# Unit rows of a mixture of experts brought in as exchanged 32x32 blocks and turned by VectorE instead of TensorE, with a reordered start

## The chip, the cores and the metric

The kernel runs on one core of a Trainium2 chip. The metric is device time in microseconds of one execution: median of three runs before the change 166.57 us (163.71 to 167.58). Engines are named as in the profile: PE (TensorE), DVE (VectorE), ACT (ScalarE), POOL (GpSimd), SP (SyncE, here only an issuer of transfers).

## The reference

Two layers with residuals on x of shape (2, 1024, 128), float32. The first is a diagonal complex recurrence (64 states); the second a mixture of eight experts, two per token, beside a shared expert.

```python
x = x + _L0_attn_ref(_layernorm(x), ...)
    # lam = exp(-exp(nu_log) + 1j*exp(theta_log)); Bu = einsum(x, B) * gamma
    # states = associative_scan over time; y = Re(states @ C^T) + x @ D^T
x = x + _L0_ffn_ref(_layernorm(x), ...)
    # logits = relu(xf @ Wr1 + br1) @ Wr2 + br2        Wr1 128x32, Wr2 32x8
    # tg, ti = top_k(softmax(logits), 2);  tg = softmax(tg / 2)
    # out = silu(xf @ Ws1 + bs1) @ Ws2 + bs2           inner width 512
    # for e in range(8): out += w_e * (silu(xf @ We1[e] + be1[e]) @ We2[e] + be2[e])
```

## The kernel before, in words

The 2048 tokens are 16 tiles of 128 rows, in four groups of four tiles. Nothing is scheduled by a tool: the order of each engine's work is the order of the calls in its block, and semaphores join the engines.

**First part (recurrence and router).** Each group is normalized, turned by PE (`first_turn`), multiplied with B (`inputs`), rotated by tables of cosines and sines, scanned on DVE (`scan`, L659), rotated back (DVE and POOL's `turn_back`) and multiplied with C (`outputs`) onto x times D (`direct`). ACT makes the two short sine vectors (L501, L502) after the sums and squares of group 1 (`sums(1)`, `squares(1)`); DVE and POOL multiply them out to 512 columns (L631 to L633, L373, L374). DVE also multiplies C by signs (`cw`, L638, L639). Then comes the second normalization (`rstd2_of`, `normalize2`), the second turn, and the router: one 32-row product per group (L1026), Relu on ACT (L455), and four products with an extra row of ones for the bias (L1038). `choose` takes the top two, `rank` and `put` give each token's row in a table sorted by expert, and POOL stores each tile's rows there with indirect transfers (`spread_x`, L419), eight a group, 32 in all. In between PE runs the shared expert in pieces (`shared_1`, `shared_2`), with ACT's `shared_silu`.

**Second part (39 units).** A unit is 128 rows of the sorted table `sorted_rows` that all belong to one expert; a row has 128 values, the expert and the address of its result (130 words, 520 bytes). SP reads the units' row numbers from a small table into registers, in three segments (units 0 to 8, 9 to 16, 17 to 38), each once its groups are stored, and issues one transfer a unit into `xg` (L300), up to eight ahead: for unit u it waits until DVE has used unit u-8 (`dest_made`). Ahead of the last segment SP also stores eight blocks of padding (L292) and waits until they have landed. Per unit PE transposes the rows (`turn_x`, L1169), ACT copies the result to SBUF (`take_x` of ACT, L558), PE does the four products up (L1184), ACT four Silu (L546), PE four products down (L1195); the order on PE is turn_x(u+1), up(u), down(u-1). DVE computes the result's address (`take_x` of DVE, L904), adds the bias and hands the result on (`take_y`, L912), and copies the expert's weights for unit u+2 into a ring of three (L899). POOL scatters the result by address (L425).

**End.** After unit 30's issue SP waits for the first 24 results and issues their return loads (`load_results`, L279); the third load stands behind unit 38's issue, and the last two (L311) wait for the last scatters. ACT and DVE weigh and add between units (`WEIGH_AT`, `ADD_AT`), SP stores the output (L307, L313, L316).

The loop that issues the unit transfers is this:

```python
for u in range(START_OF[s], START_OF[s] + n_units):
    if u >= AHEAD:
        sp.wait_ge(dest_made, u - AHEAD + 1)
    sp.dma_start(xg[:, u % AHEAD, :], xs_dram[bass.ds(rows[u - START_OF[s]], P), :]).then_inc(gathered[u % AHEAD], 16)
    if u == DONE[0] + AHEAD - 2:
        load_results(0)
        load_results(1)
```

Of the kernel before, what the change touches and what calls it, by code (L numbers as in the profile page):

```python
# [21 lines left out]
ALU = mybir.AluOpType  # L22
# [3 lines left out]
P = 128  # L26
TILES = 16
GROUPS = 4
# [15 lines left out]
ROW = C + 2  # L44
CAP = TOKENS + P
# [26 lines left out]
def seq_moe_kernel(nc, x, prm, bt, ct, dt, wr1, br1, wr2, shw, bs2, exw, be2, out):  # L72
# [4 lines left out]
    with ExitStack() as ctx:  # L77
# [3 lines left out]
        def sem(name):  # L81
# [27 lines left out]
        br1_s = sb("br1_s", [R, 1])  # L109
        wr2_s = sb("wr2_s", [R + 1, E])  # L110
# [35 lines left out]
        h1 = sb("h1", [R + 1, TOKENS])  # L146
# [41 lines left out]
        xg = sb("xg", [P, AHEAD, ROW])  # L188
# [24 lines left out]
        cst, powed, sined, angled, tabled, sin_made = (sem(n) for n in ("cst", "powed", "sined", "angled", "tabled", "sin_made"))  # L213
# [17 lines left out]
        turned_x, xgt_made, dest_made, s1_done, h_made, s2_done, ys_made, w_set = (  # L231
            sem(n) for n in ("turned_x", "xgt_made", "dest_made", "s1_done", "h_made", "s2_done", "ys_made", "w_set"))
# [22 lines left out]
        def _(sp):  # L255
# [9 lines left out]
            sp.dma_start(wr2_s[:], wr2).then_inc(ld_r, 16)  # L265
            sp.dma_start(bs2_s[:], bs2.broadcast_to([P, C])).then_inc(ld_sh, 16)
# [52 lines left out]
        def _(pool):  # L319
# [38 lines left out]
            def rstd2_of(g):  # L358
# [7 lines left out]
            rstd_from_sums(1)  # L366
# [7 lines left out]
            pool.tensor_tensor(grid[1], cs, fc, ALU.mult).then_inc(sin_made, 1)  # L374
            pool.memset(swap[:], 0.0).then_inc(cst, 1)
# [5 lines left out]
                               pattern=[[-1, P]], channel_multiplier=1).then_inc(cst, 1)  # L381
            rstd_from_sums(2)
# [57 lines left out]
        def _(act):  # L440
# [10 lines left out]
            def take_router(g):  # L451
                act.wait_ge(h1_done, g + 1)
                if g == 0:
                    act.wait_ge(ld_r, 48)
                act.activation(h1[0:R, toks(g)], RH[0:R, :], ACT.Relu, bias=br1_s[:]).then_inc(h1_made, 1)  # L455
# [41 lines left out]
            squares(1)  # L497
# [25 lines left out]
            normalize2(2)  # L523
            take_t2(2)
            normalize2(3)
            take_router(2)
            take_t2(3)
            shared_silu(2)
            take_router(3)
            for n in range(3, 10):  # L530
                shared_silu(n)
# [28 lines left out]
            take_x(0)  # L560
            take_x(1)
            for u in range(UNITS):
                unit(u, u)
                if u + 2 < UNITS:
                    take_x(u + 2)
# [8 lines left out]
        def _(v):  # L574
# [27 lines left out]
            v.memset(h1[R:R + 1, :], 1.0).then_inc(zeroed, 1)  # L602
# [3 lines left out]
            v.memset(sign[NS:P, :], -1.0)  # L606
# [642 lines left out]
```

## Time and profile before

| | us |
|---|---|
| three runs, median (lowest to highest) | 166.57 (163.71 to 167.58) |
| the profiled execution, its own time | 165.22 |
| its span in the trace | 163.5 |
| PE busy in the span | 146.2 (89%) |
| DVE, POOL, ACT busy | 119.7, 109.8, 100.6 |
| first up product of a unit to last down product | about 77 to 154 |

The span leaves out 1.7 us of the execution's own time. A busy PE is not PE at its peak, since matmuls overlap. Transfers issued by SP are not counted as busy time of an engine; they stand in the timeline under SPq, with the time that SP needed to issue them. In the transfer rows, q1 is the queue of SP and q0 that of POOL; a packet is one piece that one of 16 DMA engines moved, and the 4-byte counts that tell of a landing are packets too.

### The profile page before, as it was taken

Reading aid. Unit: us, or ns where it says so; the run is one execution under the profiler, and the core shown is the slowest. Engines: PE = TensorE matmul, PEld = TensorE weight load, DVE = VectorE, ACT = ScalarE, POOL = GpSimd, SP = SyncE. Lnnn points to the kernel's source line nnn. Section 1 sums busy time; section 2 is a strip of 40 time slices with the busy share of each in tenths; the row PEclk is TensorE's granted clock in tenths of the full one; section 3 lists DMA queues with packets and bytes.
Section 4 is the critical chain, followed back from the end, with each engine's and each line's share of the span. In section 5 each row is a group of like instructions: output and inputs, shape, how many; then the busy total and the mean of one; then the engine's idle time right before and its main releaser. Section 6 shows DMA issues by size and latency. Waiting matters only on the chain.

```text
span 163.5 us, 3538 instructions
## 1 busy us (share of the span) xinstructions
PE 146.2 (89%) x1074; PEld 121.1 (74%) x1074; DVE 119.7 (73%) x402; ACT 100.6 (62%) x326; POOL 109.8 (67%) x130
## 2 busy tenths in 40 slices
PE   6759689899889799988999999999999989999950
PEld 2335568486545577757998999999999979999840
DVE  5979999989847678988599556666656665898342
ACT  3479966554476133334966777777776767988401
POOL 5565999741777777777877778767676765675700
PEclk9987999999999999999999999999999999999997
DMA  3979960300001111441332324442210392145334
GB/s 103 243 232 413 415 243 4 115 1 0 16 33 52 52 49 65 107 125 49 98 81 61 109 83 134 99 112 80 69 48 32 85 336 66 38 162 164 113 80 131
DMA packets 19519, 18.39 MB, mean 112 GB/s; under 512 B 2620, under 2 KB 17212, under 8 KB 19500
## 3 DMA queue, kind: packets, MB, share of 16 engines
q1 hardware_dynamic: 17228, 13.47, 27.4%
q0 software_dynamic: 2272, 4.69, 8.3%
q8 instruction: 9, 0.15, 0.4%
q14 instruction: 10, 0.08, 0.2%
HBM read 11.42 MB, written 6.73 MB: 111 GB/s over the span
## 4 chain that ended last, share of the span: by engine, by line
PE 52%; DVE 23%; DMA 11%; ACT 5%; issue 3%; POOL 1%; SPq 1%; DVEq 1%; ACTq 0%; POOLq 0%
PE bank L1184 17%; PE bank L1195 16%; DMA xg<-sorted_rows 4%; PE bank L1016 3%; PE bank L1056 3%; DMA y_rows<-zs,dest_u 3%; DMA xs<-in_x 2%; DVE wring L899 2%; PE bank L995 2%; PE bank L1073 2%; PE bank L1169 2%; DMA tt<-y_rows 2%; PE bank L1026 1%; PE bank L976 1%; PE bank L1007 1%
## 5 line engine op out<-in xcount | busy, mean ns | idle before, releaser
L425 POOL DMA_INDIRECT y_rows<-zs,dest_u x39 | 48.9, 1254 | 20.4 <-DVE zs L912 18.5
L546 ACT ACTIVATE he<-bank,wring 128x128 f32<-128x128 f32 x156 | 44.5, 370 | 7.0 <-PE bank L1184 6.8
L1184 PE MATMUL bank<-xgt,wring 128*128 128x128 f32 x312 | 41.6, 277 | 0.2
L1195 PE MATMUL bank<-wring,he 128*128 128x128 f32 x312 | 41.3, 275 | 0.4 <-DVE zs L912 0.4
L419 POOL DMA_INDIRECT sorted_rows<-xr,pos_u x32 | 32.4, 1013 | 9.5 <-issue 9.5
L1184 PEld LDWEIGHTS bank<-xgt,wring 128*128 128x128 f32 x312 | 37.9, 192 | 1.0 <-DVE wring L899 0.9
L1195 PEld LDWEIGHTS bank<-wring,he 128*128 128x128 f32 x312 | 38.0, 192 | 0.6 <-DVE zs L912 0.6
L899 DVE COPY wring<-exw_s 128x1156 f32 x39 | 30.1, 774 | 6.0 <-DVE zs L912 2.1
L912 DVE TENSOR_TENSOR zs<-bank,wring 128x128 f32<-128x128 f32 x39 | 11.4, 291 | 17.7 <-PE bank L1195 17.6
L1073 PEld LDWEIGHTS bank<-shw_s,hs 128*128 128x128 f32 x128 | 16.0, 192 | 4.3 <-issue 4.1
L462 ACT ACTIVATE hs<-bank,shw_s 128x512 f32<-128x512 f32 x16 | 10.7, 680 | 11.6 <-PE bank L1056 11.6
L558 ACT COPY xgt<-bank 128x128 f32<-128x128 f32 x39 | 10.4, 266 | 11.8 <-PE bank L1169 11.7
L1056 PE MATMUL bank<-xn2t,shw_s 128*128 128x512 f32 x32 | 16.8, 606 | 0.6 <-ACT hs L462 0.6
L1073 PE MATMUL bank<-shw_s,hs 128*128 128x128 f32 x128 | 16.6, 277 | 0.0
L1169 PE MATMUL bank<-ident,xg 128*128 128x128 f32 x39 | 10.7, 275 | 1.6 <-DMA xg<-sorted_rows 1.1
L995 PE MATMUL bank<-xnt,bt_s 128*128 128x512 f32 x16 | 9.0, 681 | 1.7 <-ACT xnt L445 1.6
L553 ACT ACTIVATE tt<-tt,wk 128x128 f32<-128x128 f32 x16 | 5.6, 398 | 7.0 <-DMA tt<-y_rows 7.0
L1016 PEld LDWEIGHTS bank<-cw,tt 128*128 128x128 f32 x64 | 7.5, 192 | 2.2 <-issue 2.2
L904 DVE SCALAR_TENSOR_TENSOR dest_u<-xg,who 128x1 uint32<-128x1 f32 x39 | 8.3, 212 | 0.4 <-PE bank L1169 0.3
L492 ACT ACTIVATE xr<-x,shift,rstd 128x128 f32<-128x128 f32 x16 | 6.6, 482 | 3.1 <-POOL shift L363 2.9
L1016 PE MATMUL bank<-cw,tt 128*128 128x128 f32 x64 | 8.1, 280 | 0.0
L976 PEld LDWEIGHTS bank<-ident,xr 128*128 128x128 f32 x32 | 3.9, 150 | 5.3 <-issue 4.6
(184 smaller groups left out, 196.4 us busy)
## 6 DMA issues: line engine op xcount, KB each, us to landing
exw_s<-in_exw SPq DMA_DIRECT2D x1, 4112.0 KB, 16.6
xg<-sorted_rows SPq DMA_DIRECT2D x39, 65.0 KB
tt<-y_rows SPq DMA_DIRECT2D x3, 512.0 KB, 4.2
xs<-in_x SPq DMA_DIRECT2D x4, 256.0 KB, 4.2
out_x<-xs SPq DMA_DIRECT2D x3, 256.0 KB, 2.4
y_rows<-zs,dest_u POOLq DMA_INDIRECT x39, 2.4
sorted_rows<-pad_rows SPq DMA_DIRECT2D x8, 65.0 KB, 2.3
shw_s<-in_shw SPq DMA_DIRECT2D x1, 514.0 KB, 5.2
```

The source lines that it names most:

```text
L419: pool.indirect_dma_start(xs_dram, bass.IndirectOffsetOnAxis(pos_u[:, g, j:j + 1], 0), xr[:, TG * g + j % TG, :], None).then_inc(spread[g] ...
L425: pool.indirect_dma_start(y_dram, bass.IndirectOffsetOnAxis(dest_u[:, u:u + 1], 0), ys[:, b, :], None).then_inc(scattered[b], 16)
L546: act.activation(he[:, b, c, :], HU[b][c // 2][:, c % 2 * P:c % 2 * P + P], ACT.Silu, bias=wring[:, b, OB1 + c:OB1 + c + 1]).then_inc(h_ma ...
L899: v.tensor_copy(wring[:, b, :], exw_s[:, bass.ds(off, WCOLS)]).then_inc(w_set, 1)
L912: v.tensor_tensor(ys[:, b, :], YB[:, 0:C], wring[:, u % RING, OB2:], ALU.add).then_inc(ys_made, 1)
L995: pe.matmul(HB[n][:], bt_s[:, n, :], xnt[:, toks(g)], start=True, stop=True).then_inc(bu_done, 1)
L1016: ins = pe.matmul(y_part(g, i), part[:, g, i * P:i * P + P], cw[:, n, :], start=False, stop=(n == 1 and i == TG - 1))
L1056: ins = pe.matmul(HB[n % 2][:], shw_s[:, c * P:c * P + P], xn2t[:, toks(g)], start=True, stop=True)
L1073: ins = pe.matmul(SB[g][:, i * C:i * C + C], hs[:, g % 2, c, i * P:i * P + P], shw_s[:, OW2 + c * C:OW2 + c * C + C], start=(c == 0), stop ...
L1169: pe.transpose(TB[:, 0:P], xg[:, u % AHEAD, 0:C], ident[:]).then_inc(turned_x, 1)
L1184: ins = pe.matmul(HU[b][c // 2][:, c % 2 * P:c % 2 * P + P], wring[:, b, c * P:c * P + P], xgt[:, b, :], start=True, stop=True)
L1195: ins = pe.matmul(YB[:, 0:C], he[:, b, c, :], wring[:, b, OW2 + c * C:OW2 + c * C + C], start=(c == 0), stop=(c == IC - 1))
```

## The change

Each unit's rows come in by five transfers instead of one. Four of them bring one block column each: 32 columns of the 128 rows go to 32 partitions, with row block m of the column placed at columns 32m. A fifth brings the two extra words of each row. DVE then transposes each 32x32 block in place on its own, which gives the whole transpose. PE's `turn_x` and ACT's `take_x` are gone. The router's first product is made in four column blocks so that its Relu is one 128x128 operation, and its second is one product with a block-diagonal matrix, with the bias added by a product with a row of ones. ACT's sines come before `squares(1)`; POOL makes the sine products ahead of `rstd_from_sums(1)` and multiplies C by the signs; pieces of the shared expert are moved in PE's and ACT's order.

```diff
+BLOCK = 32
+LOADS = C // BLOCK + 1
-        xg = sb("xg", [P, AHEAD, ROW])
+        xg = sb("xg", [P, AHEAD, C])
+        xw = sb("xw", [P, AHEAD, ROW - C])
@@ SP
+            sp.dma_start(br2_s[:], br2).then_inc(ld_r, 16)
+            def load_rows(u, at):
+                b = u % AHEAD
+                blocks = xs_dram[bass.ds(at, P), 0:C].rearrange("(m i) (n j) -> n i m j", i=BLOCK, j=BLOCK)
+                for n in range(C // BLOCK):
+                    into = xg[n * BLOCK:(n + 1) * BLOCK, b, :].rearrange("i (m j) -> i m j", j=BLOCK)
+                    sp.dma_start(into, blocks[n]).then_inc(gathered[b], 16)
+                sp.dma_start(xw[:, b, :], xs_dram[bass.ds(at, P), C:]).then_inc(gathered[b], 16)
-                    sp.dma_start(xg[:, u % AHEAD, :], xs_dram[bass.ds(rows[u - START_OF[s]], P), :]).then_inc(gathered[u % AHEAD], 16)
+                    load_rows(u, rows[u - START_OF[s]])
@@ POOL
             rstd_of_first()
-            rstd_from_sums(1)
...
             pool.tensor_tensor(grid[1], cs, fc, ALU.mult).then_inc(sin_made, 1)
+            rstd_from_sums(1)
...
+            pool.wait_ge(zeroed, 3)
+            pool.wait_ge(ld_c, 32)
+            pool.tensor_scalar(cw[:, 0, :], ct_s[:, 0, :], sign[:], None, ALU.mult).then_inc(cw_made, 1)
+            pool.tensor_scalar(cw[:, 1, :], ct_s[:, 1, :], -1.0, None, ALU.mult).then_inc(cw_made, 1)
@@ ACT
-                act.activation(h1[0:R, toks(g)], RH[0:R, :], ACT.Relu, bias=br1_s[:]).then_inc(h1_made, 1)
+                act.activation(h1[:, g, :], RH[:, 0:P], ACT.Relu, bias=br1_s[:]).then_inc(h1_made, 1)
             sums(1)
-            squares(1)
             act.wait_ge(angled, 1)
             act.wait_ge(cst, 4)
             act.activation(turns[:, 1, :], angs[:, 2, :], ACT.Sin).then_inc(sined, 1)
             act.activation(turns[:, 0, :], angs[:, 3, :], ACT.Sin, bias=half_pi[:], scale=-1.0).then_inc(sined, 1)
+            squares(1)
             take_t1(0)
+            sums(2)
             normalize(1)
-            sums(2)
+            squares(2)
             take_t1(1)
-            squares(2)
...
-            def take_x(u):
-                act.wait_ge(turned_x, u + 1)
-                act.copy(xgt[:, u % RING, :], TB[:, 0:P]).then_inc(xgt_made, 1)
@@ DVE
-            v.memset(h1[R:R + 1, :], 1.0).then_inc(zeroed, 1)
+            v.memset(one_row[:], 1.0).then_inc(zeroed, 1)
...
-            v.wait_ge(ld_c, 32)
-            v.tensor_scalar(cw[:, 0, :], ct_s[:, 0, :], sign[:], None, ALU.mult).then_inc(tabled, 1)
-            v.tensor_scalar(cw[:, 1, :], ct_s[:, 1, :], -1.0, None, ALU.mult).then_inc(tabled, 1)
...
             def take_x(u):
-                v.wait_ge(turned_x, u + 1)
-                row = xg[:, u % AHEAD, :]
-                v.scalar_tensor_tensor(dest_u[:, u:u + 1], row[:, C:C + 1], who[:, u:u + 1], row[:, C + 1:C + 2],
+                b = u % AHEAD
+                v.wait_ge(gathered[b], 16 * LOADS * (u // AHEAD + 1))
+                if u >= RING:
+                    v.wait_ge(s1_done, 2 * (u - RING + 1))
+                v.transpose(xgt[:, u % RING, :], xg[:, b, :]).then_inc(xgt_made, 1)
+                v.scalar_tensor_tensor(dest_u[:, u:u + 1], xw[:, b, 0:1], who[:, u:u + 1], xw[:, b, 1:2],
                                        ALU.not_equal, ALU.add).then_inc(dest_made, 1)
...
             take_x(0)
+            take_x(1)
             for u in range(UNITS):
-                if u + 1 < UNITS:
-                    take_x(u + 1)
+                if u + 2 < UNITS:
+                    take_x(u + 2)
                 if u:
                     take_y(u - 1)
@@ PE
-                pe.matmul(RH[0:R, :], wr1_s[:], xn2t[:, toks(g)], start=True, stop=True).then_inc(h1_done, 1)
+                for i in range(TG):
+                    ins = pe.matmul(RH[R * i:R * i + R, 0:P], wr1_s[:], xn2t[:, GT * g + i * P:GT * g + i * P + P],
+                                    start=True, stop=True)
+                ins.then_inc(h1_done, 1)
...
+                of = LB[g][:, TG * g * E:TG * (g + 1) * E]
+                pe.matmul(of, one_row[:], br2_s[:], start=True, stop=False)
                 pe.wait_ge(h1_made, g + 1)
-                for i in range(TG * g, TG * g + TG):
-                    ins = pe.matmul(LB[g][:, i * E:i * E + E], h1[:, i * P:i * P + P], wr2_s[:], start=True, stop=True)
-                ins.then_inc(lg_done, 1)
+                pe.matmul(of, h1[:, g, :], wr2_s[:], start=False, stop=True).then_inc(lg_done, 1)
...
-            turn_x(0)
             for u in range(UNITS):
-                if u + 1 < UNITS:
-                    turn_x(u + 1)
                 up(u)
                 if u:
                     down(u - 1)
```

On PE, `shared_1(3)` and `shared_1(4)` now stand between `shared_1(2)` and `router(2)`, `shared_2(0)` begins before `second_turn(3)`, and `rank(2)` and `rank(3)` stand some pieces later among the shared pieces.

## Rows read from the trace of the kernel before

**Rows 1.** The page's chain that ended last, shares of the span by engine.
```profile
PE 52%; DVE 23%; DMA 11%; ACT 5%; issue 3%; POOL 1%; SPq 1%; DVEq 1%; ACTq 0%; POOLq 0%
```

**Rows 2.** Timeline of one unit on PE, transpose, up and down: start us, us, engine, line, operation.
```profile
118.78 0.27 PE L1169 MATMUL bank<-ident,xg 128*128 128x128 f32 x1
118.89 1.06 PE L1184 MATMUL bank<-xgt,wring 128*128 128x128 f32 x8
...
119.78 1.06 PE L1195 MATMUL bank<-wring,he 128*128 128x128 f32 x8
```

**Rows 3.** Groups by line: count, busy us, mean ns of one, idle before.
```profile
L546 ACT ACTIVATE he<-bank,wring 128x128 f32<-128x128 f32 x156 | 44.5, 370 | 7.0 <-PE bank L1184 6.8
L899 DVE COPY wring<-exw_s 128x1156 f32 x39 | 30.1, 774 | 6.0 <-DVE zs L912 2.1
L912 DVE TENSOR_TENSOR zs<-bank,wring 128x128 f32<-128x128 f32 x39 | 11.4, 291 | 17.7 <-PE bank L1195 17.6
```

**Rows 4.** SP's issues of the unit transfers: ns of each instruction, min/median/max.
```profile
L300 SPq FUSED_REGOPS  x39: 37/37/48, 66.0 to 134.0; - x39
L300 SPq MOVE xg<-sorted_rows x39: 29/29/38, 66.1 to 134.1; - x39
L300 SPq DMA_DIRECT2D xg<-sorted_rows x39: 332/333/1446, 66.1 to 134.2; - x39
```

**Rows 5.** SP's timeline: units 0 to 7, units 16 and 17, the padding between, units 31 to 38.
```profile
66.13 4.00 SPq L300 DMA_DIRECT2D xg<-sorted_rows  x8
...
92.43 0.33 SPq L300 DMA_DIRECT2D xg<-sorted_rows  x1
...
95.77 4.06 SPq L292 DMA_DIRECT2D sorted_rows<-pad_rows  x8
103.00 15.89 SPq L300 DMA_DIRECT2D xg<-sorted_rows  x14
128.03 1.05 SPq L279 DMA_DIRECT2D tt<-y_rows  x2
129.29 5.23 SPq L300 DMA_DIRECT2D xg<-sorted_rows  x8
```

**Rows 6.** What SP waited for: us in total, times, longest.
```profile
SPq L300 <- DVE dest_u L904: 25.9, 14, 7.0
```

**Rows 7.** Issues with fixed addresses: 32 partitions of one word, 4x128 rows, 8x128 rows.
```profile
L264 SPq DMA_DIRECT2D br_s<-in_br x1: 429/429/429, 5.3 to 5.3; - x1
L258 SPq DMA_DIRECT2D xs<-in_x x4: 419/470/507, 1.3 to 3.3; - x4
L270 SPq DMA_DIRECT2D exw_s<-in_exw x1: 673/673/673, 7.6 to 7.6; - x1
```

**Rows 8.** Queues in 104 to 108 and in 118.7 to 127.9 us: packets, MB, share of 16 engines.
```profile
q1 hardware_dynamic: 1002, 0.46, 52.2%
...
q0 software_dynamic: 160, 0.33, 10.3%
```

**Rows 9.** POOL's timeline: the second row store and the sixteenth.
```profile
45.88 1.04 POOL L419 DMA_INDIRECT sorted_rows<-xr,pos_u  x1 [0.15 <-issue]
63.63 0.96 POOL L419 DMA_INDIRECT sorted_rows<-xr,pos_u  x1 [0.30 <-issue]
```

**Rows 10.** The start: what ends before the squares and follows them on ACT, sign work on DVE.
```profile
7.62 0.20 ACT L472 ACTIVATE nmean<-xsum 128x4 f32<-128x4 f32 x1
9.41 0.23 ACT L501 ACTIVATE turns<-angs 128x49 f32<-128x49 f32 x1
13.79 0.29 DVE L638 TENSOR_SCALAR cw<-ct_s,sign 128x128 f32<-128x128 f32 x1
```

**Rows 11.** The router's second product, by line.
```profile
L1038 PE MATMUL bank<-wr_s,h 33*128 33x8 f32 x32 | 4.2, 255 | 0.0
```

**Rows 12.** The end: bias of unit 38 on DVE, and the last stores; then the return loads.
```profile
153.97 0.29 DVE L912 TENSOR_TENSOR zs<-bank,wring 128x128 f32<-128x128 f32 x1 [0.65 <-PE bank L1195]
...
tt<-y_rows SPq DMA_DIRECT2D x3, 512.0 KB, 4.2
```

More of the change, by code:

```diff
@@ L69, with seq_moe_kernel @@
 assert sum(n for _, n, _ in SEGMENTS) == UNITS
-def seq_moe_kernel(nc, x, prm, bt, ct, dt, wr1, br1, wr2, shw, bs2, exw, be2, out):
+def seq_moe_kernel(nc, x, prm, bt, ct, dt, wr1, br1, wr2, br2, shw, bs2, exw, be2, out):
     xs_dram = nc.dram_tensor("sorted_rows", [E * CAP + SPARE * P, ROW], F32, kind="Internal").ap()
@@ L108, in seq_moe_kernel @@
         wr1_s = sb("wr1_s", [P, R])
-        br1_s = sb("br1_s", [R, 1])
-        wr2_s = sb("wr2_s", [R + 1, E])
+        br1_s = sb("br1_s", [TG * R, 1])
+        wr2_s = sb("wr2_s", [TG * R, TG * E])
+        br2_s = sb("br2_s", [1, TG * E])
+        one_row = sb("one_row", [1, P])
         shw_s = sb("shw_s", [P, OB2])
@@ L145, in seq_moe_kernel @@
         ys = zs[:, 0:K, :].rearrange("p g (b c) -> p (g b) c", c=C)
-        h1 = sb("h1", [R + 1, TOKENS])
+        h1 = sb("h1", [TG * R, GROUPS, P])
         ranked = sb("ranked", [P, TILES, E])
@@ L212, in seq_moe_kernel @@
         zeroed = sem("zeroed")
-        cst, powed, sined, angled, tabled, sin_made = (sem(n) for n in ("cst", "powed", "sined", "angled", "tabled", "sin_made"))
+        cst, powed, sined, angled, tabled, sin_made, cw_made = (sem(n) for n in ("cst", "powed", "sined", "angled", "tabled", "sin_made", "cw_made"))
         act_steps, pool_steps, squared = (sem(n) for n in ("act_steps", "pool_steps", "squared"))
@@ L230, in seq_moe_kernel @@
         scattered = [sem(f"scattered{b}") for b in range(RESULTS)]
-        turned_x, xgt_made, dest_made, s1_done, h_made, s2_done, ys_made, w_set = (
-            sem(n) for n in ("turned_x", "xgt_made", "dest_made", "s1_done", "h_made", "s2_done", "ys_made", "w_set"))
+        xgt_made, dest_made, s1_done, h_made, s2_done, ys_made, w_set = (
+            sem(n) for n in ("xgt_made", "dest_made", "s1_done", "h_made", "s2_done", "ys_made", "w_set"))
         ld_y = [sem(f"ld_y{g}") for g in range(GROUPS - 1)]
@@ L523, in _ @@
             normalize2(2)
+            shared_silu(2)
             take_t2(2)
+            shared_silu(3)
             normalize2(3)
@@ L527, in _ @@
             take_t2(3)
-            shared_silu(2)
+            shared_silu(4)
             take_router(3)
-            for n in range(3, 10):
+            for n in range(5, 10):
                 shared_silu(n)
@@ L605, in _ @@
             v.memset(sign[0:NS, :], 1.0)
-            v.memset(sign[NS:P, :], -1.0)
+            v.memset(sign[NS:P, :], -1.0).then_inc(zeroed, 1)
             v.wait_ge(ld_x[0], 16)
@@ L1011, in outputs @@
                 if g == 0:
-                    pe.wait_ge(tabled, 2)
+                    pe.wait_ge(cw_made, 2)
                 for n, (part, made) in enumerate(((t1, u1_made), (t2, u2_made))):
@@ L1138, in _ @@
             shared_1(2)
+            shared_1(3)
             second_turn(2)
+            shared_1(4)
             router(2)
-            shared_1(3)
             rank(1)
+            shared_2(0, range(1))
             second_turn(3)
             logits(2)
+            shared_1(5)
             router(3)
-            shared_1(4)
+            shared_2(0, range(1, 2))
             logits(3)
-            shared_2(0, range(1))
-            shared_1(5)
-            rank(2)
-            shared_2(0, range(1, 2))
             shared_1(6)
@@ L1154, in _ @@
             shared_1(7)
-            rank(3)
-            shared_2(0, range(3, TG))
-            for g in (1, 2):
-                for i in range(TG):
-                    shared_1(IC * (g + 1) + i)
-                    shared_2(g, range(i, i + 1))
-            def turn_x(u):
-                pe.wait_ge(gathered[u % AHEAD], 16 * (u // AHEAD + 1))
-                if u:
-                    pe.wait_ge(xgt_made, u)
-                else:
-                    pe.wait_ge(padded_at, 1)
-                pe.transpose(TB[:, 0:P], xg[:, u % AHEAD, 0:C], ident[:]).then_inc(turned_x, 1)
+            shared_2(0, range(3, TG))
+            shared_1(8)
+            shared_2(1, range(1))
+            rank(2)
+            shared_1(9)
+            shared_2(1, range(1, 2))
+            shared_1(10)
+            rank(3)
+            shared_2(1, range(2, 3))
+            shared_1(11)
+            shared_2(1, range(3, TG))
+            for i in range(TG):
+                shared_1(3 * IC + i)
+                shared_2(2, range(i, i + 1))
             def up(u):
@@ L1220, in down @@
         return w.reshape(IC, P, C).transpose(1, 0, 2).reshape(P, IC * C)
+    blocks = np.zeros((TG * R, TG * E), np.float32)
+    for i in range(TG):
+        blocks[R * i:R * i + R, E * i:E * i + E] = a["ffn_Wr2"]
     arrays = {
@@ L1230 @@
         "wr1": a["ffn_Wr1"],
-        "br1": a["ffn_br1"][:, None],
-        "wr2": np.concatenate([a["ffn_Wr2"], a["ffn_br2"][None]]),
+        "br1": np.tile(a["ffn_br1"], TG)[:, None],
+        "wr2": blocks,
+        "br2": np.tile(a["ffn_br2"], TG)[None],
         "shw": np.concatenate([a["ffn_Ws1"], down(a["ffn_Ws2"]), a["ffn_bs1"].reshape(IC, P).T], 1),
```

10 lines of the change are left out of this document (3 added, 7 removed).

## Prediction

> **What bounds the kernel now.** I read the chain of waits first: PE holds 52% of it [rows 1], and by its lines the long stretch from 77 to 154 us is the products up and down of the units. The timeline of one unit [rows 2] shows why: the transpose starts 0.11 us before the first product up, the products up start 0.89 us before those down, and those down take 0.89 us again. A unit costs PE 0.11 + 0.89 + 0.89 = 1.89 us, back to back. DVE and ACT keep up beside it [rows 3]. Then I read SP, which the busy times leave out. It issues one transfer a unit and is idle between: it waited 25.9 us for DVE to free a buffer [rows 6]. What an issue costs when nothing holds it shows in the first eight: first start to last end 4.00 us [rows 5], so (4.00 - 0.33) / 7 = 0.52 us from one to the next. The eight of the padding give (4.06 - 0.33) / 7 = 0.53 [rows 5], although they need no address arithmetic but a move. The instructions seen in one issue sum to 0.037 + 0.029 + 0.333 = 0.40 us [rows 4].
>
> **The change, part by part.**
>
> *PE's transpose goes.* 39 x 0.11 = 4.3 us off PE [rows 2]. ACT's copy goes with it, which was beside PE's work. This is a gain only as long as PE is what the units wait for.
>
> *DVE's transpose comes.* No row shows one. The nearest are 128x128 operations on DVE, 0.29 us [rows 3]; below, nothing; above, the 128x1156 copy, 0.77 us [rows 3]. I take 0.29. With copy and bias DVE does 0.77 + 0.29 + 0.29, and with the one-column address operation (at most another 0.29) up to 1.64 us a unit, under PE's 1.78. In the sum it costs nothing, since the units will be further apart than that.
>
> *Five transfers a unit instead of one.* This is the step that decides. 39 x 5 = 195 issues stand on SP in a row, 156 more than now, and at 0.52 us these are 81 us more against an idle time of 25.9 [rows 5, 6]. The number of rows in a transfer does not make its issue cheaper: 32 partitions of a single word took 0.43 us where four times 128 rows took 0.47 [rows 7]. For the 32x4x32 shape from a register address there is no row. From below it costs the instructions alone, 0.40 [rows 4]; from above, 0.52 plus what the slowest four-tile load took over the one-word load, 0.507 - 0.429 = 0.08, so 0.60 [rows 5, 7]; the 0.67 of the eight-expert load [rows 7] would make it 0.76 as a far end. I take 0.52, the same SP, loop and register addresses. A unit then needs 5 x 0.52 = 2.6 us of SP against 1.78 us of PE.
>
> *When SP starts and what else it does there.* The first issue stands at 66.1 [rows 5], since all 16 stores of the first two groups must have landed, and POOL issues these one after another, the second at 45.88 and the sixteenth at 63.63 [rows 9]. That POOL sequence is what the early changes can move. The sines can start once the negated means are there, at 7.8 instead of 9.4 [rows 10], and DVE loses the sign products, 0.3 to 0.4 us of its start [rows 10]: 1.6 + 0.3 at most, and as the cosine table then waits for `normalize(0)` on DVE I take 1.5 us in all. The router's second product is 8 instructions a group now, 4.2 / 4 = 1.05 us [rows 11], and becomes 4 of the same kind, 0.5 us less; the Relu on a quarter of the columns gives some 0.3. Of this about 0.5 us lies ahead of POOL's stores. I take 2.0 us, between 0 and 3. The work put on POOL (two sign products, the sine products ahead of `rstd_from_sums(1)`) delays the normalization of group 1 by about 1 us; its products are needed only when DVE comes to `turn(1)`, behind the first group's whole rotation and scan, so it costs nothing; without that cover, 1 us. The bias load on SP puts 0.47 us [rows 7] ahead of shared weights that are used 20 us later. The moved shared pieces fill PE before the units, which then wait for their rows anyway: nothing. Start of SP: 66.1 - 2.0 = 64.1.
>
> SP's other work in between stays: from the end of unit 16's issue to the first padding 95.77 - 92.76 = 3.0; padding 4.2; its landing 103.0 - 99.8 = 3.2; the return loads 129.29 - 128.03 = 1.3; slower issues behind them 5.23 - 4.00 = 1.2 [rows 5]; the reading of the second segment's registers, bounded by the third's, 1.0. Together 13.9. Today all of it is hidden, as SP runs eight units ahead; from about unit 9 on it will not be ahead.
>
> *Behind the last issue.* `take_x(u+2)` stands ahead of `take_y(u-1)` on DVE, so DVE hands PE nothing back while it waits for a gather. The third return load stands behind unit 38's issue: 0.4 to issue and 4.2 to land [rows 12]. ACT weighs two tiles (0.7, at the 0.37 of an ACT operation on 128x128 [rows 3]), makes unit 37 (four Silu, which overlap a little, 1.1), weighs two (0.7), makes unit 38 (1.1); then the last product and the bias (0.4). That is 8.6 us. From the start of unit 38's bias to the end of the span it is 163.5 - 154.0 = 9.5 [rows 12]. Together 18.1.
>
> **Sum.** 64.1 + 195 x 0.52 + 13.9 + 18.1 = 197.5 for the span, plus the 1.7 that the execution's own time (165.22) has over its span: 199.2 us, or 97.8 + 195 times the issue cost. That profiled execution lies 1.3 us under the median of the runs shown (166.57), so I keep 199. What keeps the time at 165.2 is an issue of 0.35 us; at 0.40 it is 176, at 0.60 215.
>
> **A rule against the sum.** Rows show an issue at 0.52 us each on SP [rows 5]. The Trainium skill ("DMA: Bandwidth & Descriptors", section "Issuing engines are not separate DMA queues") says that the sequencer's time to initiate a DMA is usually small relative to the DMA itself. Here an issue is not small against 1.78 us of PE per unit once there are five; by the rule SP would drop out of the sum, which is the first rival.
>
> **Rivals.**
>
> *The gathers keep up (faster).* If issues with constant offsets from one register follow each other much closer, PE stays the bound. Then 4.3 us go with the transposes, 2.0 at the start, 0.5 with the two transposes and copies ahead of unit 0, and about 0.8 comes back as a longer wait at unit 31 behind the return loads: 165.2 - 6.0 = 159. It decides below an issue cost of (159 - 97.8) / 195 = 0.31 us. Against it: every issue in the trace, of whatever shape, took 0.33 or more without the gap behind it [rows 4, 7]. For it: nothing but the missing row. 8%.
>
> *No change measured.* The same with issues near 0.35, where the loss on SP eats the gain: 165. 2%.
>
> *The DMA engines bind (slower still).* A unit becomes 512 pieces of 128 bytes, 128 of 8 bytes and 80 counts, 720 packets. From 104 to 108 us, 1002 packets took 52.2% of 16 engines, 33 ns each, mostly rows of 520 bytes [rows 8]; the scatters took 10.3% of 9.2 us for five, 3.0 engine-us each [rows 8]. At 33 ns a unit needs 720 x 0.033 / 16 = 1.5 us, with the scatter 1.7: under SP's 2.6. At twice the price per packet it would be 3.0 + 0.2 = 3.2, and 39 x 3.2 = 125 in place of 101: 223 us. Small packets should be cheaper than rows of 520 bytes, not dearer. 7%. The Trainium skill (the same page, "Specifications") says that below 512 bytes a DMA does read-modify-write, which would be such a dearer price.
>
> **How the numbers follow.** SP's issues bind: 83%, 199 us, by itself 176 to 215. Faster by over 2% has the first rival, 8%; within 2% (about what runs of this kernel can tell from no change) 2%; slower 83 + 7 = 90%. The range 176 to 218 leaves out both cases of the other sign (10%), most of the DMA case (5%) and a tail of the likeliest (5%).
>
> **What would show it.** SP's timeline should have 195 issues about 0.52 us apart, with hardly a wait for `dest_u`; units on PE about 2.6 us apart after the first ten, and PE and DVE idle for xg; a gap of 7 to 11 us between units 16 and 17; the last issue near 179. DVE's transpose should take about 0.3 us and wait for the gathers, the 16 DMA engines stay under 70% busy. The forecast is wrong if issues of one unit follow each other at under 0.35 us, or if DMA engines are full while SP waits.

## The result, and the profile after

The changed kernel took 202.51 us (median; 201.04 to 203.25) against 165.22 (163.71 to 167.58) for the kernel before, timed in turn on one chip: ratio 1.2333, interval 1.2272 to 1.2395. It is slower by 23%. The profiled execution took 202.9 us, with a span of 201.2 at a mean granted clock of 0.93. Ratios here leave out executions that ran at a lower granted clock and over 1.5% longer (in no_moved seven of twelve, the traced one among them), so a plain median can lie above what its ratio says.

The page first: busy time by engine, the granted clock in slices, the DMA queue that SP fills, the chain of waits by engine, and one group of instructions.

```profile
PE 152.1 (76%) x1043; PEld 124.6 (62%) x1043; DVE 125.0 (62%) x439; ACT 89.4 (44%) x287; POOL 115.8 (58%) x132
...
PEclk9999999999999699999999975799999966999579
...
q1 hardware_dynamic: 39890, 13.49, 27.5%
...
SPq 44%; issue 16%; PE 13%; POOL 11%; DMA 6%; DVE 5%; ACT 3%; DVEq 0%; ACTq 0%
...
L916 DVE STREAM_TRANSPOSE xgt<-xg 128x128 f32<-128x128 f32 x39 | 12.1, 309 | 40.4 <-DMA xw<-sorted_rows 39.4
```

No engine is full. The chain that was 52% PE [rows 1] is now 44% SP's queue, and its 16% of "issue", time in which the profile shows nothing waited for, fits the pauses between SP's issues: some 0.17 us, 195 times, are 33 us. DVE's transpose takes 0.309 us, and DVE is idle 39.4 us ahead of it, waiting for gathered rows, while the transfers that bring these rows fill 27.5% of the DMA engines. What is slow is neither the data nor its use but the issuing.

SP's timeline (start, duration of a run of issues, their number):

```profile
64.22 1.89 SPq L293 DMA_DIRECT2D xg<-sorted_rows  x4
66.29 0.36 SPq L294 DMA_DIRECT2D xw<-sorted_rows  x1
66.84 1.82 SPq L293 DMA_DIRECT2D xg<-sorted_rows  x4
68.84 1.21 SPq L294 DMA_DIRECT2D xw<-sorted_rows  x1
...
78.33 1.82 SPq L293 DMA_DIRECT2D xg<-sorted_rows  x4
...
80.86 1.83 SPq L293 DMA_DIRECT2D xg<-sorted_rows  x4
...
110.47 0.35 SPq L294 DMA_DIRECT2D xw<-sorted_rows  x1
113.58 4.08 SPq L307 DMA_DIRECT2D sorted_rows<-pad_rows  x8
119.68 1.89 SPq L293 DMA_DIRECT2D xg<-sorted_rows  x4
...
158.18 3.55 SPq L293 DMA_DIRECT2D xg<-sorted_rows  x4
...
179.98 0.35 SPq L294 DMA_DIRECT2D xw<-sorted_rows  x1
180.64 0.39 SPq L285 DMA_DIRECT2D tt<-y_rows  x1
```

From 78.33 to 80.86 one unit passes: 2.53 us, 0.506 an issue. The start of SP (64.22), the padding in the middle and the last issue (end 180.33) are all there. What is missing is the wait that SP had before, 25.9 us for `dest_made` [rows 6]. These are the two longest of SP's waits now (us in total, times, longest); among all of them none is for DVE's release of a row buffer:

```profile
SPq L300 <- DVE row_i L816: 20.2, 1, 20.2
SPq L279 <- POOL pad_rows L428: 19.9, 1, 19.9
...
```

PE's timeline (start, duration, and in brackets the idle time before and its releaser), at the gap between the segments, in the steady stretch, and at the end:

```profile
124.09 2.08 PE L1211 MATMUL bank<-wring,he 128*128 128x128 f32 x8 [9.13 <-DVE zs L925]
...
142.79 1.16 PE L1211 MATMUL bank<-wring,he 128*128 128x128 f32 x8 [0.35 <-DVE zs L925]
...
186.90 2.05 PE L1211 MATMUL bank<-wring,he 128*128 128x128 f32 x8 [2.44 <-ACT he L567]
189.33 2.08 PE L1211 MATMUL bank<-wring,he 128*128 128x128 f32 x8 [0.38 <-DVE zs L925]
191.20 4.80 PE L1091 MATMUL bank<-shw_s,hs 128*128 128x128 f32 x32
```

"DVE zs" as releaser means that DVE came late, and DVE came late because its next `take_x` stood ahead waiting for rows. The same groups of eight take 1.06 to 1.16 us or 2.05 to 2.08: behind these two idle stretches, of 9.13 and 2.44 us, PE works at the lower of its two clock levels, 1.2 in place of 2.4 GHz. A window of the end (start and end, us, busy time of each engine, granted clock, DMA share, GB/s) says the same, with a granted clock of 0.64:

```profile
186.90:196.00 9.10, 8.71 (x48) 8.22 (x48) 1.37 (x4) 2.81 (x11) 3.13 (x3) 0.64 0.20 56
```

The span adds up as 64.2 to SP's first gather issue, 195 x 0.506 = 98.7 of issues, 17.4 of SP's other time up to the end of the last gather issue at 180.3, and 20.9 behind it: 201.2.

### The profile page after: what moved, and what is told of

It is laid out like the page before. It is cut to its first block, busy times and chain, and to the rows that moved or that the text cites. A ratio compares the mean times of both kernels' runs of the same rounds, so it can differ in the third digit from the quotient of the medians.

```text
span 201.2 us, 3940 instructions
## 1 busy us (share of the span) xinstructions
PE 152.1 (76%) x1043; PEld 124.6 (62%) x1043; DVE 125.0 (62%) x439; ACT 89.4 (44%) x287; POOL 115.8 (58%) x132
## 3 DMA queue, kind: packets, MB, share of 16 engines
q1 hardware_dynamic: 39890, 13.49, 27.5%
## 4 chain that ended last, share of the span: by engine, by line
SPq 44%; issue 16%; PE 13%; POOL 11%; DMA 6%; DVE 5%; ACT 3%; DVEq 0%; ACTq 0%
SPq L293 31%; SPq L294 9%; POOL sorted_rows L438 7%; PE bank L1009 3%; PE bank L1030 3%; DMA tt<-y_rows 3%; PE bank L1091 2%; PE bank L1211 2%; PE bank L1021 1%; SPq L307 1%; DMA xs<-in_x 1%; DMA sorted_rows<-xr,pos_u 1%; DMA sorted_rows<-pad_rows 1%; POOL rstd L376 1%; SPq L300 1%
## 5 line engine op out<-in xcount | busy, mean ns | idle before, releaser
L444 POOL DMA_INDIRECT y_rows<-zs,dest_u x39 | 53.1, 1361 | 55.4 <-DVE zs L925 53.8
L1211 PE MATMUL bank<-wring,he 128*128 128x128 f32 x312 | 48.2, 302 | 29.1 <-DVE zs L925 26.7
L1211 PEld LDWEIGHTS bank<-wring,he 128*128 128x128 f32 x312 | 41.9, 209 | 34.1 <-DVE zs L925 34.0
L1200 PE MATMUL bank<-xgt,wring 128*128 128x128 f32 x312 | 43.3, 284 | 2.3 <-DVE wring L908 1.2
L1200 PEld LDWEIGHTS bank<-xgt,wring 128*128 128x128 f32 x312 | 39.4, 199 | 3.3 <-DVE wring L908 2.0
L916 DVE STREAM_TRANSPOSE xgt<-xg 128x128 f32<-128x128 f32 x39 | 12.1, 309 | 40.4 <-DMA xw<-sorted_rows 39.4
L1091 PEld LDWEIGHTS bank<-shw_s,hs 128*128 128x128 f32 x128 | 18.0, 212 | 5.1 <-issue 4.3
L1091 PE MATMUL bank<-shw_s,hs 128*128 128x128 f32 x128 | 18.4, 296 | 0.0
L1074 PEld LDWEIGHTS bank<-xn2t,shw_s 128*128 128x128 f32 x32 | 5.1, 198 | 5.0 <-ACT hs L481 4.5
L990 PE MATMUL bank<-ident,xr 128*128 128x128 f32 x32 | 5.0, 278 | 4.1 <-DVE xr L610 1.7
```

The costliest lines, as they stand in the source:

```text
L444: pool.indirect_dma_start(y_dram, bass.IndirectOffsetOnAxis(dest_u[:, u:u + 1], 0), ys[:, b, :], None).then_inc(scattered[b], 16)
L1074: ins = pe.matmul(HB[n % 2][:], shw_s[:, c * P:c * P + P], xn2t[:, toks(g)], start=True, stop=True)
L1091: ins = pe.matmul(SB[g][:, i * C:i * C + C], hs[:, g % 2, c, i * P:i * P + P], shw_s[:, OW2 + c * C:OW2 + c * C + C], start=(c == 0), stop ...
L1200: ins = pe.matmul(HU[b][c // 2][:, c % 2 * P:c % 2 * P + P], wring[:, b, c * P:c * P + P], xgt[:, b, :], start=True, stop=True)
L1211: ins = pe.matmul(YB[:, 0:C], he[:, b, c, :], wring[:, b, OW2 + c * C:OW2 + c * C + C], start=(c == 0), stop=(c == IC - 1))
```

## The experiments

Twelve kernels ran. The question of the first four: is it the number of issues, the size of the packets, or the transpose on DVE, and what are the early parts worth? The cuts of code below show the lines that decide and shorten some; the counts that the waits expect, and the buffers, change with them and are left out.

**split5: the issues alone.** The kernel before, with PE's transpose, each unit's rows brought in as four transfers of 32 rows and a fifth of two words a row that nothing reads. No exchanged blocks, no transpose on DVE.

```diff
-  sp.dma_start(xg[:, u % AHEAD, :], xs_dram[bass.ds(rows[..], P), :])
+  for r0, r1 in ((0, 32), (32, 64), (64, 96), (96, 128)):
+      sp.dma_start(xg[r0:r1, u % AHEAD, :], xs_dram[bass.ds(rows_at + r0, r1 - r0), :])
+  sp.dma_start(xw[:, u % AHEAD, :], xs_dram[bass.ds(rows_at, P), C:])
```

> The kernel before with nothing changed but the number of transfers: a unit's 128 ordinary rows of 520 bytes come in as four transfers of 32 rows, and a fifth loads the two extra words into a tile that nobody reads. PE still transposes. If the number of issues on SP is the cause (195 at 0.51 to 0.52 us), the time is about that of the changed kernel plus the 2 us that its early parts gained: 202 to 206 us, with units 2.5 to 2.6 us apart. If the small packets of 128 bytes or the DVE's transpose are the cause, this kernel has neither and stays at 164 to 168 us.

Measured 206.9 us, ratio 1.2628 (1.2564 to 1.2691). Its SP timeline:

```profile
80.86 1.85 SPq L303 DMA_DIRECT2D xg<-sorted_rows  x4
...
83.43 1.85 SPq L303 DMA_DIRECT2D xg<-sorted_rows  x4
```

A unit takes 83.43 - 80.86 = 2.57 us of SP. With whole 520-byte rows and PE's transpose the kernel is as slow as the changed one, in fact 4 us slower (0.9 us above the expected range): the number of issues accounts for the loss, without the small packets and without DVE's transpose.

**split3 and split4: the slope.** The same with three transfers (32, 32 and 64 rows) and with four of 32 rows, and no fifth.

```diff
-  for r0, r1 in ((0, 32), (32, 64), (64, 96), (96, 128)):
+  for r0, r1 in ((0, 32), (32, 64), (64, 128)):             # split3
-  sp.dma_start(xw[:, u % AHEAD, :], ...)                    # split3 and split4
```

> The kernel before with a unit's rows in three ordinary transfers (32, 32 and 64 rows). By the issue theory SP needs 3 x 0.52 = 1.56 us a unit, less than PE's 1.89, but it also has 13.9 us of other work in the stretch and starts only at 66: 97.8 + 117 x 0.51 = 157 for SP, under PE's 165, so no change, 164 to 167 us. If every transfer delays the units by itself (landing, DMA engines), it is a quarter to half of the way to the five-transfer kernel's 207: 178 to 186.

> The kernel before with four transfers a unit, 156 issues. Issue theory: from the five-transfer kernel's 206.9 take 39 x 0.51 = 20: 187 us, units 2.05 us apart. A cost per packet would hardly move from the kernel before, as the packets are the same 128 rows: 165.

Measured 174.18 us for three (ratio 1.0515, 1.045 to 1.058) and 183.26 for four (1.1109, 1.1039 to 1.118). The expectation for three was wrong, by its price of an issue and by the 2.0 us of start that these kernels lack; that for four was 3.7 us too high. SP's timeline of split3, and all its issues of unit rows (ns of each instruction, min/median/max):

```profile
137.14 15.01 SPq L302 DMA_DIRECT2D xg<-sorted_rows  x24
...
L302 SPq DMA_DIRECT2D xg<-sorted_rows x117: 315/436/1295, 66.4 to 151.7; - x117
```

and of split4:

```profile
146.16 17.22 SPq L302 DMA_DIRECT2D xg<-sorted_rows  x32
...
L302 SPq DMA_DIRECT2D xg<-sorted_rows x156: 315/316/1515, 66.3 to 163.1; - x156
```

In split3 the 24 issues in a row are (15.01 - 0.4) / 23 = 0.63 us apart on average, in split4 (17.22 - 0.32) / 31 = 0.545. With the prediction's other terms, 97.8 plus 2.0 for the start, 117 x 0.63 makes 173.5 and 156 x 0.545 makes 184.8; both lie within 2 us of what was measured. For split5 the same sum, with 2.57 / 5 = 0.514, makes 200.0, which is 6.9 too little, much as for the changed kernel (below): with five issues a unit the other terms grow too. So one, three, four and five issues a unit gave 165, 174, 183 and 207 us.

The averages hide two things. The 0.545 of split4 contains a few slow issues; most units take 2.03 us, 0.508 an issue, the same price as in the changed kernel. In split3 most units take 1.80 us, 0.60 an issue, because two of the three cost more: the median of the issuing instruction is 0.475 us for 64 rows, 0.436 for the 32 rows behind it and 0.316 for the other 32, where it was 0.333 for all 128 rows in one [rows 4]. So it is not the number of rows alone, and what it is stays open. And 1.80 us is less than PE's 1.89: in split3 SP keeps up from unit to unit, but it no longer runs far enough ahead to hide its gap between units 16 and 17, and PE waits 4.41 us for rows there. That the sum comes out for three is in part luck, since behind the last issue 21.3 us pass and not 18.1.

**two_issues: the blocks without the issues.** The changed kernel with the same packets of 128 bytes, brought in by one transfer for all four column blocks and one for the two words. The exchange of the blocks is left out (all four blocks exchanged in one transfer was not tried), and the output is not the reference's.

```diff
-LOADS = C // BLOCK + 1
+LOADS = 2
-  for n in range(C // BLOCK):
-      sp.dma_start(xg[n * BLOCK:(n + 1) * BLOCK, b, :]..., blocks[n])
+  sp.dma_start(xg[:, b, :, 0:BLOCK], xs_dram[bass.ds(at, P), 0:C].rearrange("p (m j) -> p m j", j=BLOCK))
```

> The changed kernel with the same packets in fewer issues: one transfer brings 128 rows in pieces of 128 bytes (512 packets, kept apart by a gap of two words at the destination), a second one the 8-byte words. The exchange of the blocks is left out, so the experts compute on rows whose 32x32 blocks stand in the wrong place; the work of every engine is otherwise that of the changed kernel. If issues are the cause: 78 of them, 1.0 us a unit, PE binds again at about 1.78 us a unit, and the time is 157 to 161 us. If small packets, or DVE's transpose ahead of the handing back, are the cause, it stays near 202 us, or between.

Measured 163.81 us, ratio 1.0002 (0.9973 to 1.0031). The whole loss is gone with three issues fewer a unit and with 128-byte packets and DVE's transpose kept, so neither of those two causes it. The gain that was expected did not come, though. PE's timeline, behind one line of the kernel before:

```profile
76.94 1.12 PE L1184 MATMUL bank<-xgt,wring 128*128 128x128 f32 x8
```

```profile
67.49 2.07 PE L1072 MATMUL bank<-xn2t,shw_s 128*128 128x512 f32 x2 [4.29 <-ACT hs L479]
...
77.46 2.02 PE L1198 MATMUL bank<-xgt,wring 128*128 128x128 f32 x16 [1.09 <-DVE xgt L914]
...
89.56 1.16 PE L1198 MATMUL bank<-xgt,wring 128*128 128x128 f32 x8 [0.61 <-DVE wring L906]
...
98.60 1.06 PE L1198 MATMUL bank<-xgt,wring 128*128 128x128 f32 x8
...
100.39 1.06 PE L1198 MATMUL bank<-xgt,wring 128*128 128x128 f32 x8
```

In mid-stream a unit takes 100.39 - 98.60 = 1.79 us instead of 1.89: the transpose is saved. But the first product up starts at 77.46 instead of 76.94 (the line of the kernel before), PE waits for DVE in the first units, and at 67.49 it stands behind a new stall of 4.29 us and works at half clock after it. That stall led to the second set of experiments.

**gather_only and early_only: the change in two halves.** gather_only is the kernel before with the unit part of the change alone (five transfers, DVE's transpose); early_only is the changed kernel with PE's transpose and one transfer a unit put back.

```diff
 # gather_only, in SP's loop of the kernel before
-  sp.dma_start(xg[:, u % AHEAD, :], xs_dram[bass.ds(rows[u - START_OF[s]], P), :])
+  load_rows(u, rows[u - START_OF[s]])
 # early_only, in SP's loop of the changed kernel
-  load_rows(u, rows[u - START_OF[s]])
+  sp.dma_start(xg[:, u % AHEAD, :], xs_dram[bass.ds(rows[u - START_OF[s]], P), :])
```

> The kernel before with only the unit part of the change: five transfers a unit, DVE's transpose, no turn_x on PE. By the sum 202.5 + 2.0 = 204 to 205 us. If the early and moved parts are worth nothing, 202.5; if the slowdown came from them, near 160.

> The changed kernel with the unit part undone: one transfer a unit, PE's transpose and ACT's copy back, the early parts (sines first, sine products first and sign products on POOL, router in column blocks, moved shared pieces) kept. By the sum 165.2 - 2.0 = 163 us, 1 to 2% under the kernel before; if SP's start is hidden by the shared pieces ahead of unit 0, the same as before within 0.5%.

gather_only took 203.08 us (ratio 1.2355, 1.2286 to 1.2423), 1 us under its expected range, and early_only 164.43 (1.0007, 0.997 to 1.0045), the second of the two cases expected. The unit part is the whole loss. The early part is worth about 0.5 us under it, less than the two intervals can tell from nothing, and nothing where PE bounds. gather_only's SP timeline ends its gathers with

```profile
182.61 0.35 SPq L291 DMA_DIRECT2D xw<-sorted_rows  x1
```

SP started at 66.26 there, 2.0 us after the changed kernel's 64.22, and ended 2.6 us after it (182.96 against 180.33). So SP did carry the early gain to its last issue; it was lost behind it, where gather_only needs 18.7 us and the changed kernel 20.9.

In early_only the rows come earlier, but PE does not:

```profile
67.59 2.08 PE L1067 MATMUL bank<-xn2t,shw_s 128*128 128x512 f32 x2 [4.29 <-ACT hs L471]
...
77.93 1.12 PE L1202 MATMUL bank<-xgt,wring 128*128 128x128 f32 x8
```

```profile
66.65 0.31 ACT L544 ACTIVATE rising<-gates 128x128 f32<-128x128 f32 x1 [8.29 <-DVE gates L876]
66.86 1.25 ACT L471 ACTIVATE hs<-bank,shw_s 128x512 f32<-128x512 f32 x2
```

The second fence is ACT's timeline. ACT's Tanh of the gate weights waits 8.29 us for DVE; the shared Silu behind it in order are late, and PE's next shared piece waits for them. With the shared pieces moved ahead PE runs out of work there; in the kernel before, PE had 0.55 us of such a wait. early_only's first product up starts at 77.93, 1.0 us later than before, although SP starts 1.7 us earlier (64.43).

**no_moved: the moved pieces taken back.** early_only with the shared pieces in the order of before.

```diff
-            shared_silu(2)
-            shared_silu(3)
-            shared_silu(4)
+            shared_silu(2)          # ahead of the Tanh; 3 to 9 behind it, as before
-            shared_1(3) ... shared_1(4) ... shared_2(0, range(1)) ... shared_1(5) ...
+            the calls of the kernel before, in its order
```

> The kernel of early_only with the shared pieces in the order of before on PE and ACT; sines first and router in column blocks kept. Theory: early_only lost its 2 us because the moved pieces reach ACT's Tanh, which waits for DVE's gates, 4.3 us early: PE idles, and its granted clock halves behind that. Without the moved pieces that idle is about 2 us or less and the clock stays, so 163.5 us against 164.4. Rival: the moved pieces are neutral and the start of the units hangs on DVE alone: 164.4 as early_only.

Median 165.18 us (162.13 to 167.22), ratio 0.9935 (0.9889 to 0.998), about 1.1 us faster than before. The spread is wide. In the traced execution (165.16 us) PE stood at a granted clock of 0.61 from 40.0 to 57.6 us, and the units start no earlier than in early_only:

```profile
78.01 1.12 PE L1193 MATMUL bank<-xgt,wring 128*128 128x128 f32 x8
```

So the times hint that moving the pieces takes back about 1 us that the rest of the early part brings, but the interval just touches that of early_only, and no trace shows it. What is shown is the stall itself.

**gates_early and freed: what the early part lacked.** gates_early issues DVE's gate differences right behind the last choice, so that the first Tanh no longer waits. freed moves also what follows it: DVE's other gate operations go one by one between units 7 and 15, and ACT's second Tanh behind unit 14.

```diff
+            weights_of_gates()        # DVE, behind choose(3)     (gates_early)
-            weights_of_choice()       # DVE, ahead of the units   (freed)
+                weights_of_choice(u - 7)
+                if u == 14:           # ACT, in its loop over the units
+                    act.activation(wtmp[:, 1, :], wtmp[:, 0, :], ACT.Tanh, scale=0.25)
```

> The kernel of early_only with one DVE operation moved: the gates that ACT's first Tanh waits for are made right behind choose(3) instead of behind the last table. Theory: PE's 4.3 us of idle at 63 us and the half clock behind it go, but ACT's second Tanh, which stands ahead of the Silu of the last four shared pieces, still waits for DVE until 71.8, so the first unit starts as before: 163.5 to 164.5. Rival: the first wait was all of it, 4 us earlier: 160 to 161.

> As gates_early, and the rest of the gate weights is done between units 7 and 15 (DVE's steps one a unit, ACT's second Tanh behind unit 14). Nothing that ACT does for the shared pieces waits for DVE then. Theory: the shared pieces end and the first unit starts about 4 us earlier, a little of which is lost to POOL, whose row stores end at 86 us as before: 160.5 to 161.5 us, faster than both kernels. Rival: DVE's own work ahead of unit 0 sets the start: 163 to 164.

gates_early: 165.82 us, ratio 1.0095 (1.0059 to 1.0132), slower than both cases of the expectation. ACT's timeline and PE's show the first wait gone and the stall handed on:

```profile
60.38 0.31 ACT L544 ACTIVATE rising<-gates 128x128 f32<-128x128 f32 x1 [2.25 <-DVE gates L843]
...
71.27 0.22 ACT L548 ACTIVATE wtmp<-wtmp 128x16 f32<-128x16 f32 x1 [8.37 <-DVE wtmp L888]
```

```profile
72.11 2.08 PE L1067 MATMUL bank<-xn2t,shw_s 128*128 128x512 f32 x2 [5.54 <-ACT hs L471]
```

The first Tanh starts 6.3 us earlier, and the second, behind it on ACT, waits 8.37 us for DVE instead. freed removes both: **158.86 us, ratio 0.9677 (0.9625 to 0.9729)**, faster than both kernels and than expected, with one transfer a unit and PE's transpose. Its PE timeline:

```profile
70.86 1.11 PE L1210 MATMUL bank<-xgt,wring 128*128 128x128 f32 x8
```

The first product up starts at 70.86 instead of 76.94, 6.1 us earlier; from there to the end of the span are 86.1 us (157.0 - 70.86), before 86.6 (163.5 - 76.94). Freeing the gates in the kernel before, without the early part, was not tried. It could hardly have given this: from 57.60 to 76.08 us, where its units begin, PE is busy 17.93 of 18.48 us, so there is about half a microsecond to win. The rest has to come from PE having done more of the shared expert before that stretch, which the early and moved parts bring. They pay once nothing in order stands in front of them.

**two_issues_freed: DVE's transpose at its best.** freed with the two transfers and DVE's transpose of two_issues (exchange left out).

```diff
+LOADS = 2
-  pe.transpose(TB[:, 0:P], xg[:, u % AHEAD, 0:C], ident[:])
+  v.transpose(xgt[:, u % RING, :].rearrange("p (m j) -> p m j", j=BLOCK), xg[:, b, :, 0:BLOCK])
```

> The kernel of two_issues (the blocks' exchange left out, so that the experts compute on wrongly placed blocks) with the same freeing of ACT and DVE: what DVE's transpose would be worth if it cost two issues a unit. Theory: two_issues had its 0.11 us a unit in the middle (1.79 a unit) but started half a microsecond later than the kernel before; with that freed, 159.5 to 160.5 us. If DVE, which has one operation a unit more here, binds in the first units, no better than freed: 161 to 162.

Measured 161.66 us, ratio 0.9838 (0.9781 to 0.9895): slower than freed by 2.8. PE's timeline:

```profile
73.54 2.02 PE L1206 MATMUL bank<-xgt,wring 128*128 128x128 f32 x16 [3.44 <-DVE xgt L926]
```

PE has nothing to do for 3.44 us, since DVE, still busy ahead of the units in its own order, is now the one who must turn the first rows: PE starts 2.7 us later (73.54 against 70.86). The 39 x 0.10 = 3.9 us of transposes would more than bring that back, but only 1.6 do: from the first product up to the end are 84.6 us (158.1 - 73.54) against 86.1. The gain of each unit is spent again in longer distances between units: units 3 to 6, where PE waits for DVE's copy of the weights, start 2.2 to 2.5 us behind the one before (2.0 to 2.3 in freed), unit 31 2.75 (1.90), the last five 1.94 to 2.02 (1.79 to 1.90). The traced executions, 159.98 and 158.74 us, lie 1.2 apart and the medians 2.8; the traces do not show the rest.

**warm_pe and warm_tail: the half clock at the end.** Dummy products on zeros in the changed kernel: in warm_pe three in every unit, behind the products down of the unit before; in warm_tail only in the last four units, ahead of those products, two each for units 35 to 37 and ten for the last.

```diff
+                for _ in range(3):    # warm_tail: only u >= UNITS - 4, 2 each and 10 for the last
+                    pe.matmul(TB[:], zeros[:, 0:P], zeros[:], start=True, stop=True)
```

> The changed kernel with three products of zeros (bf16, 512 columns, into a bank that nobody reads) behind each unit's down on PE, so that PE idles less while it waits for rows. Theory: the tail of the changed kernel was 20.9 us from the last issue to the end against my 18.1 because PE's granted clock stood at half in it (0.93 over the span); with PE kept busy the clock stays up, SP's issues stay as they are, and the time falls by 2 to 3 us to 199.5 to 200.5. Rival: the clock in the tail costs nothing that the return load does not hide: 202.5, or longer by what the extra products cost.

> The changed kernel with products of zeros only behind the up products of the last four units (two of 0.21 us each, ten behind the last), where PE has nothing to do. In the changed kernel PE idled 2.44 us before unit 37's down, and then its granted clock was 0.64 in the mean from 186.9 to 196.0: the two down groups took 2.05 and 2.08 us, against 1.06 at full clock. Theory: the clock costs the tail about 2 us, so 200 to 201 us. Rival: the tail hangs on the return loads and the clock is hidden: 202.5.

warm_pe took 203.92 us (1.2396, 1.2333 to 1.2458): its own products left PE, at 2.43 us a unit, some three units behind SP at the end, so that 20.4 us lie behind the last gather issue, and SP's issues ended 2.7 us later in that execution (183.05). It tells nothing of what the clock costs. warm_tail took 202.72 (1.2309, 1.2233 to 1.2386), no less than the changed kernel. In its trace the clock is up:

```profile
188.76 1.05 PE L1211 MATMUL bank<-wring,he 128*128 128x128 f32 x8
190.20 1.16 PE L1211 MATMUL bank<-wring,he 128*128 128x128 f32 x8 [0.38 <-DVE zs L925]
191.20 3.74 PE L1091 MATMUL bank<-shw_s,hs 128*128 128x128 f32 x32
```

Here 19.2 us lie behind the last gather issue instead of 20.9, while SP's issues ended 1.3 us later in that execution (181.6 against 180.3), which leaves 0.4 us between the two traced spans. So the rows put the half clock of the end at 1.7 us, and the times did not confirm it. Part of what PE gains is hidden again: at 197.37 us DVE now waits 0.53 us for the last return load, where in the changed kernel it went through behind PE's last shared piece.

## Why the prediction was right

- *Five transfers a unit instead of one*, the step that decides: right. 0.506 us an issue against 0.52, 98.7 us against 101.4; split5 shows it without blocks and without DVE's transpose, and two_issues shows the loss gone with the issues. The rule of the Trainium skill ("DMA: Bandwidth & Descriptors", section "Issuing engines are not separate DMA queues") that initiating a DMA is usually small relative to it would have given the first rival; here five issues are 2.53 us of SP for each unit of 1.79 us of PE (two_issues), and the measurement decides.
- *When SP starts*: 64.2 against 64.1, right; gather_only, without the early part, starts at 66.26 and early_only at 64.43.
- *SP's other work in between*: mis-sized, 17.4 against 13.9. Its parts missed both ways. The gap between units 16 and 17 adds 8.7 us and not 10.4, mostly because the padding landed in 2.0 us and not 3.2; the return loads, the slower issues behind them and the registers add 4.0 against 3.5. What the sum did not have at all are slower issues elsewhere, 4.7 us: the fifth of unit 1, at 68.84, took 1.21 us instead of 0.35, the fifth of unit 15 1.33, and eight other units lost 0.1 to 0.7 each.
- *Behind the last issue*: mis-sized, 20.9 against 18.1. The third return load takes 5.1 us instead of 4.2, 0.8 with its issue; from there to unit 38's bias are 5.7 us instead of 4.0, as the two last products down take 2.05 and 2.08 us instead of 1.06; behind the bias 0.3. The prediction priced PE there by rows of a PE that was never idle. gather_only lost less here, which is why the 2.0 us of the early start became only some 0.5 in the time.
- *DVE's transpose*: 0.309 us against 0.29, right; nothing in the sum, right.
- *The gap* between units 16 and 17: from the end of unit 16's last issue at 110.8 to 119.68 are 8.9 us on SP, and PE is idle 9.13; forecast 7 to 11, right.
- *The sum*: 97.8 + 195 x 0.506 = 196.5, against 202.9 in the profiled execution. The 6.4 us are 0.1 of start, 3.5 of SP's other time and 2.8 behind the last issue. The forecast of 199.2 missed by only 3.7 because its dearer issue, 195 x 0.014 = 2.7 us, hid part of them: that closeness is luck.
- *The moved shared pieces: nothing*: right for the changed kernel, and for the reason given, since PE waits for its rows anyway. But the step overlooked what the move does on the way: the pieces were taken from behind a wait of ACT to ahead of it, and PE stalls 4.29 us in early_only. Where PE bounds, the early part therefore bought nothing; what the move costs in time was not settled.
- *The first rival* (gathers keep up, 159) named the right condition, but its time was too low: two_issues gave 163.8. It counted the start as 2.5 us earlier, and the first product up came 0.5 us later, behind that stall and a wait of 1.09 us for DVE's first transposes; and from there to the end it took 84.2 us against 86.6, 2.3 less and not 3.5, as PE waits for DVE in the first units.
- *The DMA engines bind*: ruled out. From 138.5 to 143.5 us the queue shows

```profile
q1 hardware_dynamic: 1413, 0.13, 23.4%
```

in 5 us: 0.234 x 5.0 x 16 / 1413 = 13.2 ns a packet, the two-word packets and the counts among them, against the 33 ns from [rows 8]. Even if the 1024 packets of 128 bytes that eight such transfers make had taken all of that time, it would be 18 ns each. The Trainium skill's statement on the same page ("Specifications") that DMA below 512 bytes does read-modify-write would have made these packets dearer than the 520-byte rows; here they are cheaper.

## What to carry to other kernels

Count issues for each queue before bytes: a transfer split in five costs its queue five times an issue, and what that queue's slack (here 25.9 us) doesn't cover goes straight into the time. Before moving work earlier, follow each engine's order past the place where it lands: a wait standing there (here a Tanh of 0.3 us waiting for DVE) decides whether the move pays, and taking away the first such wait may only uncover a second. And an operation is best placed not on the engine with the lowest busy share but on the one that gets to its first use in time; PE's transpose cost 0.11 us a unit, DVE's cost the start and waits in the first units. Issuing part of the transfers from a second engine's queue was not tried.

## What the runs showed of the hardware

- An issue from a register address on SP costs about the same for 16 KB and 1 KB: 0.506 us from one to the next, 0.316 and 0.351 us the issuing instruction itself. In split4 it was 0.508; in split3, where transfers of 32 and of 64 rows alternate, 0.60.
- A single issue can take 1 to 2 us (2.0 at the longest in the changed kernel, 1.4 before [rows 4]). What holds such an issue up, the rows do not settle.
- In the changed kernel the mean packet of SP's queue, most of them of 128 bytes, took 13.2 ns of a DMA engine; in split5, with rows of 520 bytes and the two-word transfers, 0.158 x 5.0 x 16 / 488 = 26 ns:

```profile
q1 hardware_dynamic: 488, 0.12, 15.8%
```

- After idle stretches of 2.4 to 9 us PE's next one or two groups took 2.05 to 2.08 us (eight float32 products down, or two of 512 columns), the lower clock level, instead of 1.02 to 1.16; at the end of warm_tail, kept busy, eight took 1.05 to 1.16. Not every such stretch had this: after 3.44 us in two_issues_freed sixteen products took 2.02 us, the higher clock.
